# One fused program: clearing in parts, small operations moved within a step, blocks in nine steps, a new tail

### Which function is being tuned?

```python
h = tok(x)                                   # batch norm, 3x3 depthwise convolution, linear: 8 x 4096 x 64
h = concatenate([h, txt], axis=1)            # 8 x 4224 x 64
h = h + attn(layernorm(h))                   # one head of 64, softmax over 4224 keys, cosine bias
h = h + ffn(layernorm(h))

def ffn(x):                                  # 16 experts, 2 chosen for each token
    gate_logits = x @ gate_w + gate_b
    topk_vals, topk_idx = top_k(gate_logits, 2)
    topk_w = softmax(topk_vals)
    h = relu(einsum('bsh,ehf->bsef', x, w1) + b1)         # hidden size 128
    expert_out = einsum('bsef,efh->bseh', h, w2) + b2
    moe = sum(topk_w[..., None] * take_along_axis(expert_out, topk_idx), axis=2)
    return layernorm(x + moe) * gamma + beta
```

### What does the change do?

- Zeros: the first tensor of expert rows is cleared in 32 pieces, one issued after each of ScalarE's 32 padded copies in `tokenise`; the other three are cleared in 12 pieces each from the SP queue, in steps 0 to 23 of the main loop.
- Within a step: `choose`, `mix`, `place`, the shifts and moments, the gate's matmuls and ScalarE's normalisations stand at other tiles, next to the places where TensorE weighs.
- Blocks: 48 blocks of a batch in 9 steps instead of 11; a batch's chunks are mixed from its tenth block step on.
- Tail: `tail` is replaced. Blocks alternate between two banks for each of their three stages with five loads in flight (weights from ScalarE's queue), and 22 chunks are gathered, mixed and finished over two sets of tiles; the last three row operations go from GpSimd to VectorE.

```diff
-                if q == 0:
-                    scratch.clear(act, d["nothing"], scratch.x + scratch.y, scratch.x_cleared + scratch.y_cleared)
+                    scratch.clear(act, d["nothing"], scratch.x[0], k, scratch.X_PARTS[0], scratch.x_cleared[0])
...
+    X_PARTS, PARTS = (32, 12), 12
...
+    def clear(self, eng, nothing, rows, part, parts, cleared):
+
+        some = rows.rearrange("(k r) c -> k (r c)", k=parts)[part]
+        flat = some.rearrange("(a b) -> a b", b=nothing.shape[0])
+        eng.dma_start(flat, nothing.unsqueeze(0).broadcast_to([flat.shape[0], flat.shape[1]])).then_inc(cleared, 16)
...
+        turned_tail, hid_tail, out_tail = scores[0:2], [scores[2], ps_block], tops
...
-        SPLIT_AT, LOGITS_AT, RANK_AT = 4, 8, 15
-        RATIO_AT, NORM_AT, Z_AT, AGAIN_AT, MIXED_AT = 15, 16, 18, 8, 20
+        SPLIT_AT, LOGITS_AT, RANK_AT = CUTS[1] - 1, CUTS[1] + 2, TILES - 1
+        KEYS_AT, RATIO_AT = CUTS[2] + 1, CUTS[2] + 2
...
         def block_steps(b):
-            return CHUNKS if b != BATCH - 2 else STEPS - first_step(b)
+            return CHUNKS - 2
...
+        def tail_blocks(i):
+            cut = [round(k * TB / CHUNKS) for k in range(CHUNKS)] + [TB + DRAIN]
+            return range(cut[i], cut[i + 1]) if i < CHUNKS else range(0)
...
# SP queue, each step
+                if m < scratch.PARTS:
+                    scratch.clear(sp, d["nothing"], scratch.x[1], m, scratch.PARTS, scratch.x_cleared[1])
+                    scratch.clear(sp, d["nothing"], scratch.y[0], m, scratch.PARTS, scratch.y_cleared[0])
+                elif m < 2 * scratch.PARTS:
+                    scratch.clear(sp, d["nothing"], scratch.y[1], m - scratch.PARTS, scratch.PARTS, scratch.y_cleared[1])
...
# GpSimd, tail
+            for i in range(TAIL_STEPS):
+                if tail_chunk(i) is not None:
+                    gather_tail(i)
+                if tail_chunk(i - 1) is not None:
+                    pool.wait_ge(S["y_normed"], tail_chunk(i - 1))
+                    root_y(tail_chunk(i - 1))
...
# TensorE, step and tail
                     if prep and z == CUTS[2]:
                         if rc is not None:
-                            pe.wait_ge(S["place_dve"], rc * PLACE_OPS + 2)
+                            pe.wait_ge(S["choose_dve"], rc * CHOOSE_OPS + 2)
...
+            for q in range(TB + DRAIN):
+                if q < TB:
+                    turn_tail_block(q)
+                if 1 <= q <= TB:
+                    hid_tail_block(q - 1)
+                if q >= DRAIN:
+                    second_tail(q - DRAIN)
...
# VectorE, step
-                if cp is not None:
-                    shift_of_y(cp)
-                if zc is not None:
-                    moments_z_of(zc)
-                if prep:
-                    moments_x_of(n + CHUNKS)
-                if nxt:
-                    query_low(n + 1)
                 for k in range(MAXES):
                     if nxt:
                         reduce(n + 1, k)
+                    if k == 2 and nxt:
+                        query_low(n + 1)
...
                     if k == LAST_TOP[0]:
+                        if cp is not None:
+                            shift_of_y(cp)
+                        if zc is not None:
+                            moments_z_of(zc)
+                        if prep:
+                            shift_of_x(n + CHUNKS)
+                    if k == LAST_TOP[1]:
+                        if rc is not None:
+                            choose(rc)
                         if zc is not None:
                             shift_of_z(zc)
-                        if prep:
-                            shift_of_x(n + CHUNKS)
-                        if rc is not None:
-                            choose(rc)
-                    if k == LAST_TOP[1]:
-                        if rc is not None:
-                            place(rc)
-                            mix_weights(rc)
-                        if zc is not None:
-                            low_z(zc)
                         if cc is not None:
                             mix(cc)
...
                 if nxt:
                     shift_row(n + 1)
+                if rc is not None:
+                    place(rc)
+                    mix_weights(rc)
+                if zc is not None:
+                    low_z(zc)
+                if nxt:
+                    take_row(n + 1)
                 add_update(n)
                 if table_batch(n) is not None:
                     make_table(table_batch(n))
...
+                if n + 1 + CHUNKS < STEPS:
+                    moments_x_of(n + 1 + CHUNKS)
...
# VectorE, tail
+            for i in range(TAIL_STEPS):
+                for q in tail_blocks(i):
+                    if q >= DRAIN:
+                        add_tail_bias(q - DRAIN)
+                if tail_chunk(i - 2) is not None:
+                    finish_tail_rows(i - 2)
+                if tail_chunk(i - 1) is not None:
+                    shift_of_y(tail_chunk(i - 1))
+                if tail_chunk(i) is not None:
+                    mix_tail(i)
```

More of the change, by code:

```diff
@@ L577, in fuse @@
         result = sb("result", [P, 2, NT, CH])
+        spare = probs[:].rearrange("p s q -> p (s q)")
+        TAIL_LOADS = 5
+        row_cols, fetch_cols, half_cols = HALVES * 2 * CH, 2 * NT * CH, NT * CH
+        rows_tail = [spare[:, s * row_cols:(s + 1) * row_cols].rearrange("p (s c) -> p s c", s=HALVES) for s in range(TAIL_LOADS)]
+        after_rows = TAIL_LOADS * row_cols
+        fetched_tail = [fetched[:], spare[:, after_rows:after_rows + fetch_cols].rearrange("p (k t c) -> p k t c", k=2, c=CH)]
+        after_fetched = after_rows + fetch_cols
+        y_tail = [y[:], spare[:, after_fetched:after_fetched + half_cols].rearrange("p (t c) -> p t c", c=CH)]
+        after_y = after_fetched + half_cols
+        hidden_tail = [hidden, spare[:, after_y:after_y + BLOCK]]
+        w_tail = [keys1[:, s * W_COLS:(s + 1) * W_COLS] for s in range(TAIL_LOADS)]
+        block_tail = [block_t[:], keys1[:, TAIL_LOADS * W_COLS:TAIL_LOADS * W_COLS + BLOCK]]
         SCORES = 3
@@ L619, in table_batch @@
             b, c = divmod(m - 2 - (CHUNKS - 1), CHUNKS)
-            return b if c == 0 and 0 <= b < BATCH else None
+            return b if c == 0 and 0 <= b < BATCH - 1 else None
         def first_step(b):
@@ L773, in _ @@
             next_waves(1)
-            for m in range(MACROS):
+            for m in range(STEPS):
                 if m + 2 < STEPS:
@@ L787, in _, with load_tail_rows @@
                     first_loads(table_batch(m))
+            def load_tail_rows(q):
+                if q >= TAIL_LOADS:
+                    sp.wait_ge(S["block_turned"], LAST + q + 1 - TAIL_LOADS)
+                sp.dma_start(rows_tail[q % TAIL_LOADS],
+                             scratch.x[1][ds(row_of(LAST + q), BLOCK)].rearrange("(p s) c -> p s c", s=HALVES)
+                             ).then_inc(rows_tail_in[q % TAIL_LOADS], 16)
+            sp.wait_ge(S["pv_done"], STEPS * UNITS)
+            sp.wait_ge(S["table_dve"], BATCH * TABLE_OPS)
+            all_scattered(sp, BATCH - 1)
+            for q in range(TAIL_LOADS):
+                load_tail_rows(q)
+            store(C_TAIL - 1)
+            for i in range(TAIL_STEPS):
+                for q in tail_blocks(i):
+                    if q >= DRAIN and q + TAIL_LOADS - DRAIN < TB:
+                        load_tail_rows(q + TAIL_LOADS - DRAIN)
+                    if q >= DRAIN:
+                        keep(LAST + q - DRAIN)
+                if tail_chunk(i - 2) is not None:
+                    store(tail_chunk(i - 2))
             sp.wait_ge(S["stored0"], 16 * (STEPS // 2))
@@ L887, in _, with gather_tail @@
                     gather(c_chunk(m))
+                if z_chunk(m) is not None:
+                    root_z(z_chunk(m))
+                if m and c_chunk(m - 1) is not None:
+                    finish_rows(c_chunk(m - 1))
                 if prep:
                     copy_values(m + CHUNKS)
-                if m and c_chunk(m - 1) is not None:
-                    finish_rows(c_chunk(m - 1))
+                if c_chunk(m) is not None:
+                    root_y(c_chunk(m))
                 if r_chunk(m) is not None:
                     scatter(r_chunk(m))
-                if c_chunk(m) is not None:
-                    root_y(c_chunk(m))
+            def gather_tail(i):
+                n = tail_chunk(i)
+                b, c = divmod(n, CHUNKS)
+                if c == 0:
+                    all_stored(pool, b)
+                pool.wait_ge(S["mix_dve"], (n - 2 if i >= 2 else n - 1) * MIX_OPS + MIXED)
+                for k in range(2):
+                    for t in range(NT):
+                        nc.gpsimd.indirect_dma_start(
+                            fetched_tail[i % 2][:, k, t, :], None,
+                            scratch.y[b % 2], bass.IndirectOffsetOnAxis(places[:, n % RING, k, t:t + 1], 0)
```

(114 more changed lines are left out.)

130 lines of the change are left out of this document (87 added, 43 removed).

### What does the profiler show before the change?

How to read it: one execution, slowest core, us unless ns; L and a number is a source line. 1 busy time by engine, 2 the same in 40 slices (tenths; PEclk the granted TensorE clock), 3 DMA queues, 4 the chain that set the end, 5 groups by cost and what they waited for, 6 DMA issues and landing times.

```text
span 4799.6 us, 69188 instructions
## 1 busy us (share of the span) xinstructions
PE 3625.8 (76%) x20095; PEld 2589.0 (54%) x20095; DVE 2698.0 (56%) x8287; ACT 2180.9 (45%) x5364; POOL 1546.6 (32%) x1860
## 2 busy tenths in 40 slices
PE   0011399999999999899989999999899999963320
PEld 0011266666666666666666666666666667742210
DVE  3034666666666666666666666666666666641111
ACT  0000245555555555555555555655555555541111
POOL 0000112222221434343443434434344434443236
PEclk5555599999999999999999999999999999985555
DMA  7774200001111222122222221222122222222221
GB/s 279 302 308 137 55 7 14 13 14 53 55 55 49 64 59 60 55 62 57 62 56 63 59 61 54 65 60 61 52 64 62 61 65 71 73 56 71 69 53 23
DMA packets 274994, 355.37 MB, mean 74 GB/s; under 512 B 91516, under 2 KB 255884, under 8 KB 272780
## 3 DMA queue, kind: packets, MB, share of 16 engines
q1 hardware_dynamic: 238232, 185.72, 14.4%
q10 hardware_dynamic: 2592, 113.25, 5.8%
q0 software_dynamic: 33792, 51.97, 4.1%
HBM read 278.60 MB, written 185.43 MB: 97 GB/s over the span
## 4 chain that ended last, share of the span: by engine, by line
PE 60%; issue 9%; DVE 8%; ACT 7%; POOL 4%; DMA 0%; ACTq 0%; POOLq 0%; SPq 0%
PE turned L1119 21%; PE tops L1086 10%; PE scores L1109 9%; PE scores L1110 8%; PE ps_block L1179 3%; POOL fetched L851 3%; ACT update L941 2%; ACT probs L920 2%; PE tops L1128 1%; DVE maxima L1343 1%; PE ps_block L1170 1%; PE tops L1093 1%; PE turned L1152 1%; ACT y L973 1%; DVE query L1334 1%
## 5 line engine op out<-in xcount | busy, mean ns | idle before, releaser
L1343 DVE TENSOR_REDUCE maxima<-tops 128x1 f32<-128x512 f32 x2112 | 1389.7, 687 | 657.6 <-PE tops L1086 624.3
L920 ACT ACTIVATE probs<-scores 128x384 f32<-128x384 f32 x2904 | 1349.8, 489 | 884.7 <-PE scores L1110 837.9
L1109 PE MATMUL scores<-query,keys 100*128 100x384 f32 x2904 | 1064.5, 367 | 107.1 <-ACT probs L920 106.1
L1086 PE MATMUL tops<-keys,next_q 100*128 100x512 f32 (+1 forms) x2376 | 994.5, 432 | 159.4 <-DVE maxima L1343 158.7
L1119 PE MATMUL turned<-probs,values 128*64 128x384 f32 x5808 | 1052.1, 502 | 0.0
L1110 PE MATMUL scores<-query,keys 128*128 128x384 f32 x2904 | 1002.7, 345 | 0.0
L839 POOL DMA_INDIRECT expert_rows<-split,places x528 | 516.0, 977 | 596.4 <-DVE split L1380 429.3
L1119 PEld LDWEIGHTS turned<-probs,values 128*64 128x64 f32 x5808 | 413.9, 140 | 516.8 <-issue 463.2
L1109 PEld LDWEIGHTS scores<-query,keys 100*128 100x128 f32 x2904 | 565.1, 195 | 186.3 <-ACT probs L920 163.5
L1110 PEld LDWEIGHTS scores<-query,keys 128*128 128x128 f32 x2904 | 561.7, 193 | 98.1 <-issue 0.3
L1086 PEld LDWEIGHTS tops<-keys,next_q 100*128 100x128 f32 x2376 | 450.1, 195 | 287.3 <-DVE maxima L1343 219.7
(11 more groups left out here) (148 smaller groups left out, 3806.2 us busy)
## 6 DMA issues: line engine op xcount, KB each, us to landing
w_in<-expert_weights SPq DMA_DIRECT2D x384, 192.5 KB
rows_in<-expert_rows SPq DMA_DIRECT2D x384, 128.0 KB
expert_out<-rows_out SPq DMA_DIRECT2D x384, 64.0 KB
expert_rows<-split,places POOLq DMA_INDIRECT x528, 2.2
fetched<-expert_out,places POOLq DMA_INDIRECT x528
out<-result SPq DMA_DIRECT2D x88, 96.0 KB, 1.9
next_q<-query_waves SPq DMA_DIRECT2D x88, 52.5 KB
query<-query_waves SPq DMA_DIRECT2D x88, 52.5 KB
```

Of the source, the lines that this page charges most:

```text
L920: nc.scalar.activation(probs[:, i, :], scores[t % SCORES][:, 0:CHUNK], ACT.Exp).then_inc(S["p_done"], 1)
L1086: mm = nc.tensor.matmul(tops[k % 2][:, to:to + w], next_q[0:E1, r % 2, t * P:(t + 1) * P], keys1[0:E1, p * SEQ + a:p * SEQ + a + w], start ...
L1109: nc.tensor.matmul(to, keys1[0:E1, cols], query1[0:E1, at], start=True, stop=False)
L1343: ins = nc.vector.tensor_reduce(maxima[:, t, j:j + 1], tops[k % 2][:, :], AX.X, ALU.max)
```

### What were the times without the change?

| | before |
|---|---|
| median of three runs | 4787.28 us (4780.94 to 4792.37) |
| the profiled execution, its time and its span | 4801.4 us, 4799.6 us |
| PE busy | 3625.8 us (76%) |
| DVE busy | 2698.0 us (56%) |
| ACT busy | 2180.9 us (45%) |
| POOL busy | 1546.6 us (32%) |
| queue q10, the zeros | 113.25 MB, 5.8% of the 16 DMA engines' span |

### Faster or slower?

The kernel now needs 16.9% less time.

The changed kernel takes 3976.02 us (median of four runs, 3971.66 to 3980.52), the kernel before 4785.51 us in the same comparison: a ratio of 0.8308, 95% interval 0.8293 to 0.8323. It is 809 us faster, against a forecast of 520 us.

The account below looks back on a forecast made before the run. VectorE, starved by zeros, should limit tokenise; PE, busy 547 of 600 us, the loop; PE's blocks plus waits the tail's first part. 4787 - 265 (first phase) - 205 (tail) - 50 (loop) = 4267 us, 8 in 10 between 4150 and 4370.

Parts of the forecast that it names:

- The loop, forecast at 50 us with an uncertain sign: Main loop: PE busy 547 of 600 us; moving small VectorE operations to where PE weighs wins part of remaining 9%.
- The first phase, forecast at 265 us: Tokenise: VectorE's waits of 215.78 and 101.55 us, laid to zeros delaying image pairs, shrink or vanish; 265 us saved.
- A wait of about 40 us: Tokenise: VectorE's first wait, 215.78 us before, falls to about 40 us; the second vanishes.
- the 75 MB of later zeros are hidden: Main loop: the other 75 MB of zeros go behind the first 24 steps, where queues are nearly idle, at no cost.
- the named way to a slower end: Main loop: later zeros and new VectorE order each delay PE 7 us or more in 88 steps; about 4900 us.
- packing the blocks into nine steps changes nothing: Main loop: packing blocks into nine steps leaves the work unchanged.
- The tail, forecast at 205 us: After the loop: 325 us against 530, from 40 us lead-in, 150 us of blocks and 135 us of last chunks.
- The two causes that were forecast: Tail's first part: each block is a serial 4.15 us chain through one bank, and mixing is chained behind each group.

### Why was the prediction wrong?

The direction held, the size did not: 4267 us were forecast, in a range from 4150 to 4370, and 3976 us measured. The gain has three parts of about the same size, one after the other in time: 292.5 us in the first phase, 283.5 us in the loop of 88 steps, 252.3 us in the tail. Of the 308 us by which the three beat their forecasts, 233.5 fall to the loop.

- **The loop, forecast at 50 us with an uncertain sign, gained 283.5 us. This is the step that failed.** The prediction saw PE busy for 547 of 600 us and held that moving small VectorE operations could win part of the remaining 9%. Three things were wrong with it. First, it expected part of the idle time to go, and three quarters went: it fell from 272.1 to 63.5 us in the loop. It came from two places in each step, VectorE's small operations ahead of the first row maxima (156.3 us of waits for a bank, 41.4 us after) and ScalarE's normalisations between exponentials (106.1 us, none after). Second, the prediction named VectorE only; the wait on ScalarE was worth nearly as much. Third, it took busy time as fixed work. PE's busy time fell by 74.9 us for the same matmuls, since the granted clock in the loop rose from 0.97 to 1.00 (busy time at 1.2 GHz fell from 189.2 to 23.8 us). With VectorE's shift, moments and query put back at the head of the step the kernel took 4154.1 us, with ScalarE's normalisations put among the exponentials again, though not all at their old tiles, 4103.2 us, and with both 4252.0 us, its loop 3630.2 us long against 3636.9 us before: the places of these operations are the main cause.
- **The first phase, forecast at 265 us, gained 292.5 us.** The zeros were the cause, as forecast: with all of them issued at once again the kernel took 4259.0 us, and waits of 205.67 and 103.22 us came back. But the way they did it was half right. The prediction had VectorE behind matmuls that need the next pair of images while a queue full of zeros holds these up, both times. For the first, 215.78 us, that is wrong: those images had landed by 27 us, and it was ScalarE, which pads them, that stood in the issue of the zeros until 266 us. For the second, 101.55 us, it is right, by way of the small loads of attention weights: SP waited 122.1 us for them before it asked for the next images. That the sum still came near is in part luck, since issuing small pieces behind the padded copies ends both. A wait of about 40 us was expected to stay; it was 3.00 us, with 11.07 and 8.07 us beside it. Which of the two ways alone would cost how much was not tried. The Trainium skill, DMA: Bandwidth & Descriptors, in the section on queues, rings and completion order, says that each DMA engine goes round its queues packet by packet; the trace agrees: between 60 and 270 us the two queues moved 1138 and 1334 packets, and 63.83 and 0.25 MB.
- **That the 75 MB of later zeros are hidden held exactly.** The loop lasts 3353.42 us with them and 3353.71 us without. With that, the named way to a slower end (zeros and the new order delaying PE by 7 us a step) fell: steps without blocks went from 37.6 to 35.9 us; steps with blocks took 41.4 us for the most part before (some 46), and with five blocks 38.3 us, with six 39.9 us after (some 46.7).
- **That packing the blocks into nine steps changes nothing held as a sum.** With the blocks in eleven steps the loop was 25.1 us shorter and the tail 21.8 us longer.
- **The tail, forecast at 205 us, gained 252.3 us.** The old tail was read too long, 530 us and not 518.7: its last chunks followed every 12.7 us, not 18.5. The new one was sized too high in both parts: 48 blocks in 126 us, not 150, and 104 us for the last chunks, not 135, as GpSimd's six gathers and one root (8.4 us) set the pace and the mixing (forecast at 11 us) hides beside them. The two causes that were forecast, a block's chain through one bank and mixing chained behind each group, are both in the traces. With the blocks of the tail done one after another they took 177.8 us and the kernel 4026.6 us, so the overlap of blocks is worth 52 us. The other 133 us of the blocks are shorter pauses at the ends of groups, 18 us in all and not 116 (in the old trace PE waits 12.2 us for a chunk's mixing at each of ten groups), and 0.76 us less from block to block. This split is read from rows; which edit of the new tail freed the groups' ends is argued and was not tried by itself.

### What carries over to other kernels?

Where the main engine is busy nine tenths of the time, list who lets it wait and at which instruction of the repeated step; a wait of one or two us that stands at the same place in 86 steps can go for the most part or altogether, by moving its cause to where the main engine has a few microseconds of its own work. Look at the granted clock before calling busy time fixed: idle time that goes may give back clock as well, and waits too short for the profile's modelled ends read as busy time. Bulk writes that nobody waits for soon belong behind a stretch with idle queues, in pieces, and not ahead of small loads; and an engine that has work of its own should not issue them in one go.

### What did the runs show of the hardware?

- A queue of large writes beside a queue of small loads: about as many packets of each were moved (1138 and 1334 in 210 us), so that loads of 190 bytes on average got 0.4% of the bytes (0.25 of 64.10 MB).
- Issuing large writes held the issuing engine: of ScalarE's 32 issues of zeros in a row the first 11 took about 0.8 us each (one 1.3), the others 2.4 to 19.3 us, 246 us in all. Issued one behind each copy they took about 0.73 us each.
- The granted clock of the loop went with the waits on VectorE: 0.97 with 156.3 us of them (before), 0.97 with 160.8 us (its operations put back), 1.00 with 41.4 us (after); with VectorE's and ScalarE's put back it was 0.98, with 160.1 us. With ScalarE's normalisations put back it stayed at 1.00, although PE was idle for 129.4 us (3474.78 - 3345.38); those waits on ScalarE were 1.2 us at most, the longest on VectorE in the run at 0.97 was 5.1 us. What decides is open.
